# Cross-attention: the rests of two heads in one turn of TensorE, with a reordered start and end

## What was changed

The two "R" items of a pair are always taken into the same gap. The first only waits for its bank; the second makes all eight matmuls of both, in turn between the row half of head 0 and of head 1. The rest of the diff reorders the start (two pieces of the first pair's keys ahead of the first products in place of three, and another spread of the products over the next items), places the shifts of the first unit before the values' loads, and at the end copies the last unit's output in four parts and moves the residual's matmuls.

```diff
@@ -87,10 +87,10 @@
 
 
 
-SOON, MAXIMA_SOON, MAXIMA_LATER = 2 * KPIECES, 2, 4
-FIRST_KEYS = KPIECES - 1
+MAXIMA_FIRST, SOON, MAXIMA_SOON, MAXIMA_LATER = 1, 2 * KPIECES, 2, 4
+FIRST_KEYS = 2
 WARM_UP = 48
-WARM_BEHIND = {("pq", 0, HALVES - 1): 12, ("fk", 0, 0): 4, ("fk", 0, 1): 4, ("fk", 0, 2): 12}
+WARM_BEHIND = {("pq", 0, HALVES - 1): 12, ("fk", 0, 0): 4, ("fk", 0, 1): 12}
 
 
 
@@ -124,16 +124,17 @@
         maxima = []
         for u in range(UNITS):
             maxima += period(u)
-        self.maxima, self.taken, self.owed = maxima, 0, {}
+        self.maxima, self.taken, self.owed, self.over = maxima, 0, {}, 0
 
         self.first = self.add([("pq", 0, m) for m in range(HALVES)] + [("fk", 0, j) for j in range(FIRST_KEYS)])
         later = ([("pk", 0, 0, j) for j in range(KPIECES)] + [("gk", 0, j) for j in range(KPIECES)]
                  + [("pv", 0, j) for j in range(VPIECES)] + [("pk", 0, 1, j) for j in range(KPIECES)])
         start = len(self.items)
-        self.take_maxima(QTILES)
-        self.add([("fk", 0, FIRST_KEYS)])
+        for j in range(FIRST_KEYS, KPIECES):
+            self.take_maxima(QTILES)
+            self.add([("fk", 0, j)])
         for n, it in enumerate(later):
-            self.take_maxima(MAXIMA_SOON if n < SOON else MAXIMA_LATER)
+            self.take_maxima(MAXIMA_FIRST if n < KPIECES else MAXIMA_SOON if n < SOON else MAXIMA_LATER)
             self.add([it])
         self.take_maxima(len(period(0)) + LEAD - self.taken)
         self.ahead = range(start, len(self.items))
@@ -179,7 +180,12 @@
     def take_maxima(self, count):
 
         items = []
-        for it in self.maxima[self.taken:self.taken + count]:
+
+        last = self.taken + count - self.over
+        self.over = 0
+        if last and self.maxima[last - 1:last] and self.maxima[last - 1][0] == "R" and self.maxima[last - 1][3] == 0:
+            last, self.over = last + 1, 1
+        for it in self.maxima[self.taken:last]:
             items.append(it)
             self.taken += 1
             for u in [u for u in self.owed if self.taken == self.owed[u]]:
@@ -352,6 +358,7 @@
         norm_step = sem("norm_step")
         z_ready = sem("z_ready")
         out_written = sem("out_written")
+        last_out = sem("last_out")
         last_turned = sem("last_turned")
         last_rden = sem("last_rden")
         last_normed = sem("last_normed")
@@ -479,9 +486,9 @@
             load_kq(0, 1)
             sp.wait_ge(act_took, took(plan.at["pv", 0, VPIECES - 1]))
             store_v(0)
+            place_shift(0)
             sp.wait_ge(v_written, 16)
             load_v(0, 0)
-            place_shift(0)
             load_v(0, 1)
             sp.wait_ge(k_written[1], 16 * KQ_STORES)
             sp.wait_ge(keys_ones[2], 1)
@@ -786,7 +793,6 @@
             ctx_high(2)
             take_first(plan.at["fk", 0, 1])
             ctx_high(3)
-            take_first(plan.at["fk", 0, 2])
             act.wait_ge(wv_loaded, 16)
             act.activation(wparts[HI][:, 2, :, :], w_in[:, 2], ACT.Copy).then_inc(weights_hi, 1)
             for n in plan.ahead:
@@ -832,7 +838,12 @@
                 if g == 0 and b:
 
                     act.wait_ge(item_made, plan.at["o", b - 1, QTILES - 1] + 1)
-                act.activation(o_out[:, g, :], o_bank, ACT.Copy).then_inc(o_copied, 1)
+                if s < TILES - 1:
+                    act.activation(o_out[:, g, :], o_bank, ACT.Copy).then_inc(o_copied, 1)
+                    return
+                for t in range(QTILES):
+                    cols = slice(t * P, (t + 1) * P)
+                    act.activation(o_out[:, g, cols], o_bank[:, cols], ACT.Copy).then_inc(last_out, 1)
 
             for s in range(0, plan.wide_from, 2):
                 exps(s, 0)
@@ -1071,11 +1082,17 @@
                                    keys[g][rows, p, c * BANK:(c + 1) * BANK], start=True, stop=True)
                 elif it[0] == "R":
                     _, u, p, i = it
+                    if i == 0:
+
+                        return
                     g = u % GROUPS
-                    rows = slice(TILE * i, TILE * i + PROD)
                     for t in range(QTILES):
-                        mm = pe.matmul(bank[:, t * EVEN:(t + 1) * EVEN], qrys[g][rows, p, t * P:(t + 1) * P],
-                                       keys[g][rows, p, WIDE * BANK:WIDE * BANK + EVEN], start=True, stop=True)
+                        for i, to in ((0, bank_of(n - 1)), (1, bank)):
+                            rows = slice(TILE * i, TILE * i + PROD)
+                            mm = pe.matmul(to[:, t * EVEN:(t + 1) * EVEN], qrys[g][rows, p, t * P:(t + 1) * P],
+                                           keys[g][rows, p, WIDE * BANK:WIDE * BANK + EVEN], start=True, stop=True)
+                            if t == QTILES - 1 and i == 0:
+                                mm.then_inc(item_made, 1)
                 elif it[0] == "m":
                     u = it[1]
                     pe.wait_ge(neg_ready, u + 1)
@@ -1200,6 +1217,9 @@
                                    start=(kt == 0), stop=(kt == KTILES - 1))
                 mm.then_inc(pv_done, 1)
 
+            def keep(t):
+                pe.matmul(sums[t], ident[:, :], y[:, t, :], start=True, stop=False)
+
             pe.wait_ge(ident_made, 1)
 
             def warm(count):
@@ -1246,17 +1266,18 @@
                 scores_of_pair(s, 0)
                 scores_of_pair(s, 1)
                 times_v(s - 1)
+            pe.wait_ge(resid_ready, QTILES * BATCHES)
+            keep(2)
             times_v(TILES - 1)
 
-            pe.wait_ge(resid_ready, QTILES * BATCHES)
-            for t in range(QTILES - 1):
-                pe.matmul(sums[t], ident[:, :], y[:, t, :], start=True, stop=False)
-            pe.wait_ge(o_copied, UNITS)
+            keep(0)
             for t in range(QTILES):
+                pe.wait_ge(last_out, t + 1)
                 for g in range(GROUPS):
                     mm = pe.transpose(ring[t][:, g * P:(g + 1) * P], o_out[:, g, t * P:(t + 1) * P], ident[:, :])
                 mm.then_inc(last_turned, 1)
-            pe.matmul(sums[QTILES - 1], ident[:, :], y[:, QTILES - 1, :], start=True, stop=False)
+            keep(1)
+            keep(3)
 
             def turn_back(t):
                 pe.wait_ge(last_normed, t + 1)
```

## The program it belongs to

```python
q_ = (q @ Wq + bq).reshape(b, lq, N_HEAD, qh)      # b=8, lq=512, 16 heads of 16
k_ = (k @ Wk + bk).reshape(b, lv, N_HEAD, qh)      # lv=1601
v_ = (v @ Wv + bv).reshape(b, lv, N_HEAD, vh)
scores = jnp.einsum('bqhd,bkhd->bhqk', q_, k_) / np.sqrt(qh)
attn = jax.nn.softmax(scores, axis=-1)
out = jnp.einsum('bhqk,bkhd->bqhd', attn, v_).reshape(b, lq, V_DIM)
x = q + (out @ Wo + bo)
return (x - mean(x)) / sqrt(var(x) + 1e-5) * ln_g + ln_b
```

## Where the time went without the edit

| | |
|---|---|
| time, median of 3 runs | 1296.27 us (1286.38 to 1296.74) |
| the profiled execution's own time | 1286.38 us |
| its span in the profile | 1284.6 us |
| TensorE (PE) busy | 1253.4 us, 98% |
| VectorE (DVE) busy | 1087.4 us, 85% |
| ScalarE (ACT) busy | 982.5 us, 76% |
| chain that ended last | PE 88%, DVE 6%, ACT 4%, issue 2% |

### Its profile

How to read it: one execution, slowest core, us unless ns; L and a number is a source line. 1 busy time by engine, 2 the same in 40 slices (tenths; PEclk the granted TensorE clock), 3 DMA queues, 4 the chain that set the end, 5 groups by cost and what they waited for, 6 DMA issues and landing times.

```text
span 1284.6 us, 22857 instructions
## 1 busy us (share of the span) xinstructions
PE 1253.4 (98%) x8636; PEld 598.3 (47%) x8636; DVE 1087.4 (85%) x1972; ACT 982.5 (76%) x1894; POOL 418.0 (33%) x351
## 2 busy tenths in 40 slices
PE   8999999999999999999999999999999999999987
PEld 7644544444444454444544454444544445444323
DVE  6799789898889878998789978889788987899942
ACT  5367788777887778877787777877788777887885
POOL 5652205442072510816026340543307251021301
PEclk9999999999999999999999999999999999999999
DMA  6667273825645264732739237373463617362100
GB/s 182 199 157 175 56 159 96 150 101 101 153 93 126 86 131 123 142 87 86 144 106 185 86 78 159 95 150 102 96 158 79 124 34 136 118 133 37 35 1 17
DMA packets 49334, 143.67 MB, mean 112 GB/s; under 512 B 13604, under 2 KB 16164, under 8 KB 49220
## 3 DMA queue, kind: packets, MB, share of 16 engines
q1 hardware_dynamic: 34248, 101.94, 35.4%
q0 software_dynamic: 14832, 40.27, 12.5%
q10 hardware_dynamic: 144, 0.00, 0.0%
HBM read 87.84 MB, written 53.35 MB: 110 GB/s over the span
## 4 chain that ended last, share of the span: by engine, by line
PE 88%; DVE 6%; ACT 4%; issue 2%; POOL 0%; DVEq 0%; POOLq 0%; ACTq 0%
PE psum L1198 29%; PE psum L1164 27%; PE psum L1070 9%; PE psum L1125 7%; PE psum L1102 6%; DVE mx L919 5%; PE psum L1077 2%; PE psum L1145 2%; PE psum L1091 2%; ACT probs L808 2%; ACT probs L817 2%; PE psum L1132 1%; PE psum L1207 1%; PE psum L1115 1%; PE psum L1082 1%
## 5 line engine op out<-in xcount | busy, mean ns | idle before, releaser
L919 DVE TENSOR_REDUCE mx<-psum 128x1 f32<-128x512 f32 x1536 | 970.3, 683 | 123.6 <-PE psum L1070 123.2
L808 ACT ACTIVATE probs<-psum 128x512 f32<-128x512 f32 (+1 forms) x1592 | 838.0, 600 | 192.0 <-PE psum L1164 190.1
L1164 PE MATMUL psum<-qrys,keys 50*128 50x512 f32 (+1 forms) x1592 | 548.7, 437 | 6.6 <-ACT probs L808 5.8
L1070 PE MATMUL psum<-keys,qrys 48*128 48x512 f32 x1536 | 528.2, 437 | 5.1 <-DVE negT L952 1.5
L1164 PEld LDWEIGHTS psum<-qrys,keys 50*128 50x128 f32 (+1 forms) x1592 | 253.2, 181 | 413.8 <-ACT probs L808 377.3
L1198 PE MATMUL psum<-probs,vals 128*17 128x512 f32 (+1 forms) x3328 | 437.9, 598 | 3.5 <-ACT probs L817 1.0
L1070 PEld LDWEIGHTS psum<-keys,qrys 48*128 48x128 f32 x1536 | 241.9, 185 | 24.2 <-DVE mx L919 8.0
L586 POOL TENSOR_TENSOR high<-whole,zero 128x1604 fp32r<-128x1604 f32 (+1 forms) x21 | 53.2, 2535 | 480.4 <-ACT whole L758 450.7
L1198 PEld LDWEIGHTS psum<-probs,vals 128*17 128x17 f32 (+1 forms) x3328 | 55.1, 95 | 135.8 <-issue 107.2
L615 POOL TENSOR_TENSOR rstd<-mv,eps 128x1 f32<-128x1 f32 x32 | 6.5, 203 | 286.6 <-DVE mv L970 215.5
L1102 PE MATMUL psum<-ctxT,wparts 128*128 128x402 f32 (+1 forms) x384 | 87.5, 363 | 3.9 <-DVE negT L952 3.7
(11 more groups left out here) (104 smaller groups left out, 633.6 us busy)
## 6 DMA issues: line engine op xcount, KB each, us to landing
keys<-kparts SPq DMA_DIRECT2D x62, 401.0 KB, 9.1
vunits<-v_stage SPq DMA_DIRECT2D x8, 1768.0 KB, 6.0
vals<-vunits SPq DMA_DIRECT2D x32, 442.0 KB, 4.9
keys<-kparts SPq DMA_DIRECT2D x62, 200.5 KB, 8.0
kparts<-high POOLq DMA_DIRECT2D x15, 802.0 KB, 8.2
kparts<-whole POOLq DMA_DIRECT2D x15, 802.0 KB, 10.2
ctx_in<-in_ctxT SPq DMA_DIRECT2D x7, 1604.0 KB, 6.7
qrys<-qparts SPq DMA_DIRECT2D x62, 128.0 KB, 9.1
```

Of the source, the lines that this page charges most:

```text
L808: act.activation(probs[0:rows, s % PBUFS, h * BANK:(h + 1) * BANK], s_bank[n % SBANKS][0:rows, :], ACT.Exp, scale=SCALE).then_inc(probs_re ...
L919: dve.tensor_reduce(mx[u % 2][:, i, p, t, c:c + 1], bank, AX.X, ALU.max).then_inc(dve_took, 1)
L1070: mm = pe.matmul(bank, qrys[g][rows, p, t * P:(t + 1) * P], keys[g][rows, p, c * BANK:(c + 1) * BANK], start=True, stop=True)
L1164: pe.matmul(s_bank[n % SBANKS][0:w, :], keys[g][rows, p, kt * P:kt * P + w], qrys[g][rows, p, :], start=True, stop=True).then_inc(scores_r ...
```

## On the chip

The kernel now needs 0.63% more time.

The changed kernel took 1298.53 us (median of 20 executions, 1291.30 to 1304.82) against 1290.26 us for the kernel before (20 executions beside them, 1286.15 to 1296.74). The ratio is 1.0063 with a 95% interval of 1.0047 to 1.0078: slower by 0.6%, where 0.9% faster was forecast. The profiled execution of the changed kernel took 1297.24 us and has a span of 1295.4 us, 10.8 us more than that of before.

A forecast was written before the change was run, and what follows sets the result against it. TensorE, busy 98% of the span, was taken to bound the kernel nearly everywhere. Rests 10 us, start 1 us and end 1 us sum to 12 us: 1296 - 12 = 1284 us, range 1269 to 1298.

The forecast's parts named there:

- The start: At the start, products fill the 1.5 us in which TensorE waited for the split context; 1 us won.
- The rests: In 64 pairs of heads, rests in turn between row halves should overlap; about 0.15 us won per pair, 10 us in all.
- The way to the other side: Both heads need free banks at once: 0.42 us wait per pair, 27 us over 64 pairs; over 1% slower: 0.08.
- The end: At the end, the residual matmuls, 1.6 us, go mostly ahead of the last copy; 1 us won.

## Review

### Why the prediction was wrong

Slower by 8.3 us was measured where 12 us less was forecast; the terms in turn. The forecast stood on 1296.27 us, a median of three executions; the median of 20 is 1290.26 us, so the forecast's base was about 6 us too high.

**The start, forecast -1 us: the step that failed worst, and the main cause.** I took it that products in TensorE's first wait would fill idle time, and looked at waits alone, not at the clock that the old start kept up. In the profiled execution of the changed kernel the granted clock is 0.5 of full speed from 21.3 to 41.7 us, right after TensorE had waited 0.86 and 0.52 us for VectorE; six projection matmuls take 2.37 us in place of 1.36, and the first score matmul starts at 80.64 us in place of 72.37, 8.3 us later. With the new start alone in the kernel before, none of twelve executions took under 1293.4 us, where 15 of 23 of the kernel before took under 1291; the ratio is 1.0040 (1.0022 to 1.0059). With 24 more idle transposes (of the identity, whose result nothing reads) in the same order of work, the profiled execution kept the clock at full speed through the start and reached its first score at 72.19 us. So up to the first score the order of work costs nothing by itself; the lower clock does.

The kernel before loses the clock too, in some of its executions; with the new start it does so in nearly all. The granted clock, averaged over an execution, was 0.994 or lower in 20 of 51 executions of the kernel before, in 19 of 20 of the changed kernel, and in all twelve with the new start alone. That is how 8.3 us in one trace becomes 5.1 us between the medians with and without the new start (1294.37 and 1289.27). What is left at one clock is smaller: the one execution of the changed kernel with 0.998 took 1291.30 us, and three of the kernel before with 0.998 took 1287.35 to 1288.04, so about 3.3 to 4.0 us less.

**The rests, forecast -10 us: wrong in sign.** The rests are the products of a head's last 65 keys, eight small matmuls for the two heads of a pair. The step was that a head's rests, four in a row on one row half, overlap with little, so that alternation would win 0.15 us in each of 64 pairs. But the halves of the array go on by themselves. One rest lasts 0.26 us, and on one half they start 0.12 us apart, so eight one after the other would need 1.10 us; four and then four took 0.65 us in the kernel before, and eight alternating 0.64 us. With the alternation undone and all else as changed, a pair in the start took 0.65 us and the kernel 1297.17 us, no sooner and no later than the changed kernel beyond the intervals. The eight rests of 33 of the 64 pairs already lay within 0.65 to 0.86 us in the kernel before, so the change brought only 31 pairs together; and where a head's four rests stood alone, in 0.63 us, a score of 0.52 us ran beside them. The 0.21 us by which a stretch with a head's rests was longer than an ordinary one was thus no price that alternation could take back. Instead the change cost time: 3.0 us from the first to the last score in the changed kernel, 3.4 with the old start put back.

**The way to the other side, +27 us: the right mechanism, far too large.** I had named the wait for two banks at once, at one reduction of 0.42 us for each of 64 pairs. It is there: the weight loads of the rests wait 5.0 us for VectorE in place of 0.6. A unit is a batch and four heads, 32 in all; from the first score of the second unit to that of the 29th the clock stayed up in the traces compared. With each head waiting for its own bank only, the wait fell to 0.4 us and half of the loss in this stretch went (1030.38 us, against 1031.25 in the changed kernel and 1029.42 before). The other half stays when both rests merely stand in one gap; that the next gap, left empty, is the reason was not shown. Of the 3.0 us, 1.2 lie outside this stretch, and no run divides them.

**The end, forecast -1 us:** it gave 0.42 us (17.70 in place of 18.12 us from the last score on). The sign was right, the size about half.

The sum of the trace is 8.27 + 3.02 - 0.42 = 10.9 us, and the spans differ by 10.8. The medians differ by 8.3 us; the profiled execution of the kernel before, at 1286.38 us, is one of its fastest, and its median has executions at the lower clock in it.

What stays open is what makes the clock fall more often. A wait by its length does not tell it: the kernel before waited 1.51 us in one piece before 18.19 us and kept the clock. The twelve idle transposes that it has behind the third piece of keys are not enough: taken from the kernel before alone, the ratio was 1.0004 (0.9981 to 1.0026). And the new start is enough to lose the clock, but not needed for it: with the old start put back in the changed kernel the median stayed at 1296.67 us, ratio 1.0056 (1.0029 to 1.0083), more than the 2.8 us by which its profiled span, with the clock up, exceeds that of the kernel before. Its six executions at 1296 us or above had a mean clock of 0.986 to 0.990, the other four 0.996 to 1.000. Whether the rests in one gap make the clock fall more often, or the six are chance in ten, the runs do not show.

### What to carry to other kernels

Where a start is held together by idle work on TensorE, price a reordering by the granted clock as well as by the waits: here a wait of 1.5 us to be filled stood against 8.3 us at the lower clock. Several executions, each with its mean granted clock, are needed to see how often it falls. Before pairing matmuls of two row halves by hand, compare the length of a run of them with count times step (the time between starts on one half): eight rests took 0.65 us, where 1.10 was the time one after the other, so they overlapped already. Taking two items as one makes the first wait for what the second needs: the rests' wait for VectorE went from 0.6 to 5.0 us.

### What the hardware showed unexpectedly

Matmuls on the two row halves passed each other: a score that stands behind eight rests in the program started at 181.40 us, before the last two of them at 181.42 us and later.

The granted clock is not the same in executions of one program: averaged over an execution it ran from 0.986 to 0.999 in 51 executions of the kernel before, 31 of them at 0.996 or above (1285.88 to 1290.22 us) and 20 at 0.994 or below (1290.79 to 1297.03 us). Among the profiled executions of four kernels that place the first pair's keys as the kernel before does, two kept it up to the first score (72.37 and 72.24 us), and two did not (78.55 us with twelve idle transposes fewer, 77.94 us with the rests together and each waiting for its own bank).
